# Second graph stage: the second normalisation of a graph moves into the next graph's round

**Profiler page.** The page is one execution under the profiler, slowest core; times in us unless marked ns, Lnnn a source line. Parts: engine busy times, 40 slices in busy tenths (PEclk is TensorE's granted clock), DMA queues, the critical chain, the costliest instruction groups (busy, mean ns, idle before and its releaser), DMA issues. The chain is left out here.

```text
span 6600.3 us, 102260 instructions
## 1 busy us (share of the span) xinstructions
PE 5873.0 (89%) x29118; PEld 4098.8 (62%) x29118; DVE 5019.6 (76%) x9365; ACT 3265.9 (49%) x6025; POOL 1711.4 (26%) x3544
## 2 busy tenths in 40 slices
PE   9998999999988886399999999487676999999999
PEld 6667999999977775266666666354343444444444
DVE  8993333333348887799999999798686999999998
ACT  6662222222224443266666666121124777777777
POOL 3330000000004443266656655137561000000000
PEclk9999999999989998699999999799787999999999
DMA  4440000000014444122222222126453212222221
GB/s 135 135 137 21 0 0 0 0 0 0 0 45 153 153 153 141 60 72 72 73 75 72 72 75 73 33 101 217 160 203 109 83 64 83 77 74 72 83 83 45
DMA packets 359366, 528.00 MB, mean 80 GB/s; under 512 B 28208, under 2 KB 298160, under 8 KB 359248
## 3 DMA queue, kind: packets, MB, share of 16 engines
q1 hardware_dynamic: 322944, 400.58, 18.6%
q0 software_dynamic: 36304, 126.13, 5.6%
HBM read 297.48 MB, written 229.13 MB: 80 GB/s over the span
## 5 line engine op out<-in xcount | busy, mean ns | idle before, releaser
L1712 PE MATMUL t_fetched<-t_wpart,t_onehot 128*128 128x512 f32 x4096 | 1221.1, 420 | 36.1 <-DVE t_tout L1817 15.9
L1817 DVE SCALAR_TENSOR_TENSOR t_tout<-t_fetched,t_top,t_tout 128x1024 f32<-128x1024 f32 x896 | 1149.1, 1282 | 35.5 <-PE t_fetched L1712 4.5
L580 PEld LDWEIGHTS l_ps<-hx,l_whh 128*128 128x128 f32 x8192 | 962.5, 193 | 16.8 <-DVE hx L521 3.7
L580 PE MATMUL l_ps<-hx,l_whh 128*128 (+1 forms) x8192 | 950.5, 275 | 3.2 <-DVE hx L521 3.2
L1712 PEld LDWEIGHTS t_fetched<-t_wpart,t_onehot 128*128 128x128 f32 x4096 | 691.2, 188 | 269.0 <-DVE t_tout L1817 131.5
L545 ACT ACTIVATE l_act<-l_ps 128x128 f32<-128x128 f32 x1024 | 284.1, 278 | 1054.0 <-PE l_ps L580 1054.0
L2634 DVE SCALAR_TENSOR_TENSOR f_line<-f_hinge,f_vec,f_line 128x1024 f32<-128x1024 f32 x512 | 656.8, 1283 | 60.3 <-ACT f_hinge L2518 30.6
L2140 PE MATMUL ts_fetched<-t_wpart,ts_onehot 128*128 128x512 f32 x1608 | 509.5, 452 | 161.2 <-ACT ts_onehot L2115 71.3
L512 DVE TENSOR_TENSOR l_ig<-l_act 128x128 f32<-128x128 f32 x256 | 74.8, 292 | 592.1 <-ACT l_act L545 592.1
L2140 PEld LDWEIGHTS ts_fetched<-t_wpart,ts_onehot 128*128 128x128 f32 x1608 | 308.5, 209 | 309.9 <-DVE ts_tout L2208 196.2
L567 PE MATMUL l_ps<-hx,l_wih 128*128 (+1 forms) x2048 | 497.5, 386 | 1.0 <-DVE l_ps L505 1.0
(11 more groups left out here) (383 smaller groups left out, 10615.0 us busy)
## 6 DMA issues: line engine op xcount, KB each, us to landing
t<-t_tout SPq DMA_DIRECT2D x128, 512.0 KB, 2.6
f_t<-t SPq DMA_DIRECT2D x64, 1024.0 KB, 5.2
g_adj<-in_adj SPq DMA_DIRECT2D x128, 256.0 KB, 3.0
g_adjt<-in_adjt SPq DMA_DIRECT2D x128, 256.0 KB, 2.8
t_x<-x_normalised SPq DMA_DIRECT2D x130, 128.0 KB, 2.3
g_x<-in_x SPq DMA_DIRECT2D x64, 256.0 KB, 2.8
x_kept<-g_x SPq DMA_DIRECT2D x64, 256.0 KB, 2.2
g_x<-x_kept SPq DMA_DIRECT2D x64, 256.0 KB, 2.8
```

Source lines behind the costliest of these rows:

```text
L580: mm = pe.matmul(ps_g[s][q][:, c2, r, :], w_hh[:, k, row:row + P], hx[:, k, ds(t, 1), :].rearrange("p o b -> p (o b)"), start=False, stop= ...
L1712: mm = pe.matmul(fetched[c % RING][:, h * CH:(h + 1) * CH], one_hot[g][:, c % GRP * P:(c % GRP + 1) * P], w_part[part][:, k, h * CH:(h + 1 ...
L1817: dve.scalar_tensor_tensor(t_out[j][:, :], column[:, :], value, t_out[j][:, :], ALU.add, ALU.max)\
```

**Old kernel.**

| what | value |
|---|---|
| time, median of 3 | 6599.22 us |
| span of the profiled execution | 6600.3 us |
| first and last normalisation of the stage (line 964) start | 1942.9 and 2599.7 us |
| VectorE busy, 2200 to 2400 us | 165.36 of 200 us |
| ScalarE busy, 2200 to 2400 us | 94.81 of 200 us |
| GpSimd busy, 2200 to 2400 us | 87.16 of 200 us |
| TensorE waits for `hs` before the aggregation (line 925), 2000 to 2300 us | 17.5 us in 29 waits |
| TensorE waits for `xn` before its transpose (line 875), 2000 to 2300 us | 13.7 us in 29 waits |

**Computes.**

```python
# layer 0 leaves x (after a graph part and an LSTM part with prefix and suffix sums)
x = x + _L1_gnn_ref(_layernorm(x), adj, W, b)
x = x + _L1_ffn_ref(_layernorm(x), ...)

def _L1_gnn_ref(x, adj, W, b):
    adj = adj + eye(n)
    deg_inv_sqrt = where(isinf(adj.sum(-1) ** -0.5), 0, adj.sum(-1) ** -0.5)
    adj_norm = deg_inv_sqrt[:, :, None] * adj * deg_inv_sqrt[:, None, :]
    h = einsum('bnf,fo->bno', x, W)
    return einsum('bnm,bmo->bno', adj_norm, h) + b
```

**Change tried.** The block that writes `xn3_out` leaves the end of VectorE's round, where it worked on the graph at lag 3, and goes into the next round as lag 4, between the addition of `x2b` and the first normalisation `xn`. It waits for the same semaphores. No other engine's program changes.

```diff
@@ VectorE, body of stage_gnn1
                     wait_past(dve, x3_ready, n - 1)
                     dve.tensor_tensor(x2b[j][:, :, :], x2[:, :, :], b_all[:, :, :], ALU.add).then_inc(x2b_ready, 1)
+                if live(4):
+                    n, i, j = graph(4)
+
+                    dve.wait_ge(rstd3_ready, n + 1)
+                    wait_past(dve, x3t_stored[j], 48 * i)
+                    normalised(n, xn3_out[j], x3, mv3, rstd3, xn3_ready)
+                if live(2):
+                    n, i, j = graph(2)
 
                     dve.wait_ge(rstd_ready, n + 1)
                     wait_past(dve, xt_done, n)
@@
                     dve.tensor_tensor(s[j][:, :, :], x1_in[j][:, :, :], h2[:, :, :], ALU.add).then_inc(s_ready, 1)
-                if live(3):
-                    n, i, j = graph(3)
-
-                    dve.wait_ge(rstd3_ready, n + 1)
-                    wait_past(dve, x3t_stored[j], 48 * i)
-                    normalised(n, xn3_out[j], x3, mv3, rstd3, xn3_ready)
-
             rounds(dve, body)
```

**Forecast.** VectorE was taken to set the 10.32 us round, TensorE to take over at 9.24 us: 62 x 1.08 = 67 us, trimmed to 65 us for contention, giving 6534 us, range 6523 to 6558 us.

**Outcome.** The edit saved 1.2% of the run time.

The changed kernel takes 6520.53 us (median of four runs, 6517.1 to 6522.59) against 6599.88 us for the kernel before timed with it: 79.35 us less, ratio 0.9877 with a 95% interval of 0.9863 to 0.9891. Timed again in a later series it took 6522.15 us against 6606.85 us, ratio 0.9871 (0.9856 to 0.9886).

What follows compares the result with a forecast made beforehand.

Steps and rivals of the forecast that it cites:

- allowance for contention: VectorE's operations stretch beside GpSimd's (0.99 against 0.74 us), so the forecast gain was trimmed from 67 to 65 us.
- VectorE's order was the limit: In-order VectorE sets the 10.32 us round, idling 0.69 and 0.86 us for GpSimd's root; TensorE is close behind.
- both halves of the move: x2 starts 1.34 us earlier; the moved 0.74 us normalisation fits VectorE's 0.86 us idle time between x2b and xn.
- VectorE's new round: With x2 starting 1.34 us earlier, VectorE's round in this stage could fall from 10.32 to 8.98 us.
- the floor set by TensorE: TensorE, idle 1.08 us a round, takes over as limit at 9.24 us; over 62 rounds this gives 67 us.

**Why the time fell, and why by more than was forecast.**

The forecast was 6534 us, 65 us less, with a range of 6523 to 6558 us; measured were 6520.53 us, 79.35 us less. The mechanism was forecast rightly, and what failed is the size of one term, the shortest round that TensorE can sustain: 9.24 us in the forecast, 8.65 us in the runs. A small allowance for contention failed too.

**The cause of the gain.** VectorE executes the stage's round in order, and that order was the limit. Before, it stood idle twice a round for a reciprocal root made by GpSimd: 0.69 us ahead of the normalisation of x3 at the end of its round, and 0.86 us ahead of the normalisation xn. The change takes the normalisation of x3 out of the first place and puts it into the second wait. x2 then starts right behind s, and the 0.73 us of work fill a wait that VectorE had anyway. The mean distance from x2 to x2 fell from 10.23 to 8.91 us, and 63 such distances make 83.1 us in the trace; the kernel took 79.35 us less (ratio 0.9877, 0.9863 to 0.9891). The stages behind it start that much earlier and the FFN stage is as long as it was.

**Right: VectorE's order was the limit, not TensorE.** Adding 0.43 us of TensorE work a round (the transposes of x3 done twice) to the kernel before cost nothing, ratio 0.9998. Moving two small VectorE operations, logit and picked, into the 0.86 us wait of the kernel before won 23.1 us.

**Right: both halves of the move pay.** The forecast said x2 would start 1.34 us earlier and the moved block would fit into the 0.86 us. With the block one place later, behind xn, only 49.8 us came instead of 84.7 us in the same series: the remaining 34.9 us are what filling the wait is worth.

**Right: VectorE's new round.** Forecast were 10.32 - 1.34 = 8.98 us; the mean of the stage is 8.91 us.

**Wrong: the floor set by TensorE.** The forecast took TensorE's idle time, 1.08 us a round (20.9 us in 200), as all that it could give back, and so put the new round at 9.24 us, 67 us less in all. TensorE did the same work in less: it can sustain a round of 8.65 us. Where VectorE's round was shortened further in the changed kernel, by moving logit and picked ahead of xn (6507.92 us), TensorE's product y started every 8.67 us. Where GpSimd's addition to adjt was held back as well (6507.45 us), the round was 8.65 us and VectorE waited 0.35 us a round for TensorE. Where the slack hid is seen in TensorE's timeline. First the kernel before, around its two waits:

```profile
2216.80 0.63 PE L875 MATMUL g_ps_h<-g_ident,g_ht 128*128 128x128 f32 x4
2218.16 1.99 PE L925 MATMUL g_ps_agg<-g_hs,g_adjt 128*128 128x256 f32 x8 [0.72 <-ACT g_hs L834]
2219.99 0.60 PE L875 MATMUL g_ps_xn3t<-g_ident,g_xn 128*128 128x128 f32 x4
2221.07 0.66 PE L875 MATMUL g_ps_t<-g_ident,g_xn 128*128 128x128 f32 x4 [0.48 <-DVE g_xn L964]
2221.63 0.69 PE L884 MATMUL g_ps_y<-g_whf,g_before 128*128 128x256 f32 x2
```

and the same five groups in the changed kernel with logit and picked ahead of xn:

```profile
2210.47 0.63 PE L875 MATMUL g_ps_h<-g_ident,g_ht 128*128 128x128 f32 x4
2210.94 1.93 PE L925 MATMUL g_ps_agg<-g_hs,g_adjt 128*128 128x256 f32 x8
2212.70 0.60 PE L875 MATMUL g_ps_xn3t<-g_ident,g_xn 128*128 128x128 f32 x4
2213.14 0.60 PE L875 MATMUL g_ps_t<-g_ident,g_xn 128*128 128x128 f32 x4
2213.58 0.60 PE L884 MATMUL g_ps_y<-g_whf,g_before 128*128 128x256 f32 x2
```

From start to start the five groups take 2221.63 - 2216.80 = 4.83 us in the first and 3.11 us in the second: 1.72 us less, where the idle times in brackets are 0.72 + 0.48 = 1.20 us. The rest is in what counts as busy: a group of four transposes is shown as 0.60 us long, yet the next group starts 0.44 us behind its start when nothing holds it, so 0.16 us of every gap is covered by the modelled end of the group ahead of it, and the groups behind a wait are longer themselves (aggregation to next group 1.83 instead of 1.76 us, transpose of xn to y 0.56 instead of 0.44 us).

The timeline of the kernel before already held the right floor:

```profile
2211.24 0.60 PE L884 MATMUL g_ps_y<-g_whf,g_before 128*128 128x256 f32 x2
...
2213.83 0.60 PE L875 MATMUL g_ps_x3t<-g_ident,g_x 128*128 128x128 f32 x4
...
2214.26 1.89 PE L903 MATMUL g_ps_w<-g_w,g_xnt 128*128 128x256 f32 x8
```

From y's first product (2211.24) to the transposes of h (2216.80) every group follows the last without a wait: 5.56 us. With no wait behind it, a group of four transposes takes 0.43 us to the next start (2213.83 to 2214.26). Three such groups are left (h, xn3, xn), and the aggregation with 1.83 us: 5.56 + 3 x 0.43 + 1.83 = 8.68 us.

The Trainium skill, page "Perfetto Trace Analysis", section "Tensor Engine Instruction (MATMUL, LD_WEIGHTS)", says that TensorE's end times are estimated from the instruction and not observed, and its section "Identifying the Most-Contended Engine" that the matmul busy share is no good measure of headroom. This case's trace agrees, with 199.55 us busy in 200 and still 14.2 us to win; the page's reason, that pipelined instructions look smaller in the trace, does not fit here, where the groups look longer than their distance from start to start. Without the floor of 9.24 us the forecast would have been VectorE's own: 62 x 1.34 = 83 us, 6516 us.

**Wrong: the allowance for contention.** The forecast took off 2 us, since the two engines would be nearly level and xn takes 0.99 us beside GpSimd's work where the same pair of operations takes 0.74 us elsewhere. The effect is real: with GpSimd's addition to adjt held back until x3 is done, xn takes 0.73 us and the changed kernel 6506.36 us, 15 to 16 us less. But it was there before and after alike (0.99 and 1.00 us), so the move did not pay it anew, and nothing was to be taken off. The Trainium skill, page "SBUF — State Buffer", section "SBUF: two separate sides", says that GpSimd shares a pair of ports with VectorE's operations in a 2-port mode or with two SBUF inputs, and that the loser blocks fully. The trace agrees that xn is slowed and that the statistics, which read one input, are not (0.75 us beside the addition and without it). Whether xn's operations are in such a mode no run shows. A full block the trace does not show either: xn starts 0.07 us behind the addition, and its two operations grew by 0.27 us together beside 0.92 us of GpSimd work.

**What sets the round after the change.** VectorE still: its own work and 0.26 us of waiting for GpSimd's root. TensorE follows a quarter of a microsecond behind. Doubling the transposes of x3 cost 13 to 14 us and not the 26 us of the added work. Each of two edits that shorten VectorE's round (logit and picked into the wait, GpSimd's addition away from xn) won 14 to 16 us, and both together won no more than one; with both, VectorE waits for TensorE, which is the limit there. With one of them alone the two engines are nearly level (8.67 us a round against 8.65). A further gain would need less TensorE work in the round, which was not tried.

**What to carry to other kernels.**

When an in-order engine waits twice a round for a slow helper, look for work whose own inputs are long ready and issue it inside a wait, in the next round if need be: the price to expect is the wait that disappears plus what the moved work fills. Bound the gain by the next engine's start-to-start distances between groups that follow each other without a wait, not by its busy share. A slowdown that the rows of before already contain is not charged again to a change that leaves the overlap as it was, but it may be worth removing by itself.

**What was not expected of the hardware.**

- TensorE shown as 99.8% busy (199.55 of 200 us) still took 1202 instead of 1168 matmuls into 200 us once its waits of about 0.2 us a round were gone. With `dinv` ahead of `rstd3` on GpSimd it is shown 200.00 us busy with the same 1168 matmuls, so even a full busy share does not say that TensorE is the limit.
- VectorE's normalisation is 37% longer (1.00 instead of 0.73 us) beside two GpSimd additions of 128x128, and VectorE's statistics beside the same additions are not longer at all (0.75 us). A single added wait on GpSimd was worth 15 to 16 us.
